# One of 27 gathered fields is fetched row by row from SP's queue

## The edit

In each of the first 15 tiles the last field of the order is no longer gathered by POOL. SP loads its 128 ids into registers, 16 at a time, and issues one transfer for each row; the row's two halves of 512 bytes go to places 144 floats apart, in one of two new buffers. The ids of these fields are loaded into SBUF ahead of it. The last unit's turn on PE waits for all 128 rows and turns them with the unit's gathered fields.

```diff
+SINGLE = 1
+AT_A_TIME = 16
+
+APART = P + 16
...
+def singles(t, n_tiles):
+    return 0 if t == n_tiles - 1 else SINGLE
...
-    n = n_fields - h
+    n = n_fields - h - singles(t, n_tiles)
...
+    single = of_tile[:, :, len(fields) - SINGLE:].transpose(2, 0, 1).reshape(-1, P)
...
+        single_rows = [sb(f"single_rows{u}", [P, SINGLE, DC, APART]) for u in range(2)]
+        single_ids = sb("single_ids", [TILES, SINGLE, P], I32)
...
+            def fetch_singles(t):
+                if t > 1:
+                    sp.wait_ge(ring_ready, DC * (use_no[t - 2, "c", UNITS - 1] + 1))
+                for f in range(SINGLE):
+                    first, count = sum(table_rows[:fields[N - SINGLE + f]]), table_rows[fields[N - SINGLE + f]]
+                    of_field = table[first:first + count, :]
+                    for p in range(0, P, AT_A_TIME):
+                        _, row_of = nc.values_load_multi_w_load_instructions(
+                            single_ids[t:t + 1, f, p:p + AT_A_TIME], engines=[mybir.EngineType.SP], min_val=0, max_val=count - 1,
+                            skip_runtime_bounds_check_because="an id is a row of its table")
+                        for a in range(AT_A_TIME):
+                            sp.dma_start(single_rows[t % 2][p + a:p + a + 1, f, :, 0:P],
+                                         of_field[bass.ds(row_of[a], 1), :].rearrange("r (c d) -> r c d", c=DC)
+                                         ).then_inc(singles_landed[t % 2], 16)
...
+            sp.dma_start(single_ids[:], ids_single).then_inc(single_ids_landed, 16)
             load_hot_ids(1)
...
+            sp.wait_ge(single_ids_landed, 16)
             for t in range(TILES):
+                if singles(t, TILES):
+                    fetch_singles(t)
                 if t + 2 < TILES:
                     sp.wait_ge(one_hot_made, max(made_by(t, h) for h in range(hots(t, TILES))))
                     load_hot_ids(t + 2)
...
                 pe.wait_ge(rows_landed[n % ROWS], landed_count(n))
+                come = [rows[n % ROWS][:, a, :].rearrange("p (c d) -> p c d", c=DC) for a in range(len(slots))]
+                if k == UNITS - 1 and singles(t, TILES):
+                    pe.wait_ge(singles_landed[t % 2], 16 * P * SINGLE * (t // 2 + 1))
+                    come += [single_rows[t % 2][:, f, :, 0:P] for f in range(SINGLE)]
                 for c in range(DC):
                     ring_free(use, c)
-                    for a in range(len(slots)):
-                        last = pe.transpose(ring_ps[use % RING][:, c, a, :], rows[n % ROWS][:, a, c * P:(c + 1) * P], ident[:])
+                    for a, field in enumerate(come):
+                        last = pe.transpose(ring_ps[use % RING][:, c, a, :], field[:, c, :], ident[:])
                     last.then_inc(ring_ready, 1)
...
+                if k == UNITS - 1:
+                    slots = range(slots[0], N)
```

More of the change, by code:

```diff
@@ L118, in lay_out_ids @@
     looked_up = of_tile[:, :, :HOT].transpose(0, 2, 1).reshape(-1, P)
-    return np.ascontiguousarray(np.concatenate([gathered, looked_up]), dtype=np.int32)
+    single = of_tile[:, :, len(fields) - SINGLE:].transpose(2, 0, 1).reshape(-1, P)
+    return np.ascontiguousarray(np.concatenate([gathered, looked_up, single]), dtype=np.int32)
 def first_rows(_, table_rows, fields):
@@ L158, in dlrm_tower @@
     cold_no = {unit: n for n, unit in enumerate(cold)}
-    assert all(max(map(len, of_tile)) <= FG and of_tile[-1][-1] == N - 1 for of_tile in units_of)
+    assert all(max(map(len, of_tile)) <= FG and of_tile[-1][-1] == N - 1 - singles(t, TILES) for t, of_tile in enumerate(units_of))
     assert sorted(uses) == sorted([(t, "c", k) for t, k in cold]
@@ L242, in dlrm_tower @@
         rows_landed = [sem(f"rows_landed{r}") for r in range(ROWS)]
+        single_ids_landed = sem("single_ids_landed")
+        singles_landed = [sem(f"singles_landed{u}") for u in range(2)]
         ring_ready = sem("ring_ready")
@@ L287, in dlrm_tower @@
         ids_cold = ids[0:n_rows, :].rearrange("(p a) b -> p (a b)", p=P).rearrange("p (t f) -> p t f", f=N)
-        ids_hot = ids[n_rows:, :].rearrange("(t h) s -> t (h s)", h=HOT)
+        ids_hot = ids[n_rows:n_rows + TILES * HOT, :].rearrange("(t h) s -> t (h s)", h=HOT)
+        ids_single = ids[n_rows + TILES * HOT:, :].rearrange("(f t) s -> t f s", f=SINGLE)
         @block.sync
```

## The computation

```python
# 2048 samples, 32 fields; a table has 1000, 1250 or 12500 rows of 256 float32
e = jnp.stack([tbl_f[ids[:, f]] for f in range(32)], axis=1)      # [2048, 32, 256]
iu, ju = jnp.triu_indices(32, k=1)
z = jnp.einsum('bnd,bmd->bnm', e, e)[:, iu, ju]                   # 496 dot products
h = jnp.concatenate([z, dense_ctx], axis=1)                       # [2048, 512]
h = jnp.maximum(h @ W_top1 + b_top1, 0.0)
h = jnp.maximum(h @ W_top2 + b_top2, 0.0)
y = h @ W_top3
```

## Baseline

| | before |
|---|---|
| time, median of 3 runs | 590.68 us (588.98 to 593.0) |
| profiled execution, its own time | 590.6 us |
| span of the profile | 588.5 us |
| PE busy (weight loads beside it) | 534.4 us, 91% (495.3 us) |
| POOL busy | 423.2 us, 72% |
| DVE, ACT busy | 293.4 us, 161.2 us |
| POOL's gathers | 433, mean 975 ns |
| packets of POOL's queue, of SP's queue | 20784 (34.2% of 16 DMA engines), 8837 (7.5%) |
| the chain that ended last | PE 66%, POOL 15%, DMA 9%, issue 6% |

### One profiled run, no edit

The page is one execution under the profiler, slowest core; times in us unless marked ns, Lnnn a source line. Parts: engine busy times, 40 slices in busy tenths (PEclk is TensorE's granted clock), DMA queues, the critical chain, the costliest instruction groups (busy, mean ns, idle before and its releaser), DMA issues.

```text
span 588.5 us, 29291 instructions
## 1 busy us (share of the span) xinstructions
PE 534.4 (91%) x13555; PEld 495.3 (84%) x13555; DVE 293.4 (50%) x945; ACT 161.2 (27%) x324; POOL 423.2 (72%) x440
## 2 busy tenths in 40 slices
PE   0356999999999999999999999998999999999996
PEld 0346888999999998999899898988989998899885
DVE  3768564463636545463745446364454635451222
ACT  3364123232222222222222222221222222221221
POOL 6878777777777777777777777777777777777700
PEclk9998999999999999999999999999999999999998
DMA  8994434343343434343343434344343433333300
GB/s 208 271 280 134 132 105 128 109 125 112 106 130 109 132 105 130 111 128 106 110 126 109 130 104 132 106 112 127 107 128 111 130 106 109 108 105 110 109 5 3
DMA packets 29742, 71.29 MB, mean 121 GB/s; under 512 B 10049, under 2 KB 10449, under 8 KB 29621
## 3 DMA queue, kind: packets, MB, share of 16 engines
q0 software_dynamic: 20784, 56.78, 34.2%
q1 hardware_dynamic: 8837, 12.64, 7.5%
HBM read 69.38 MB, written 0.01 MB: 118 GB/s over the span
## 4 chain that ended last, share of the span: by engine, by line
PE 66%; POOL 15%; DMA 9%; issue 6%; DVE 4%; ACT 1%; SPq 0%; POOLq 0%
PE ring_ps L378 24%; POOL rows L347 15%; PE dots_ps L398 14%; PE ring_ps L365 14%; DMA rows<-in_table,ids_all 8%; PE feat_ps L419 8%; PE hid_ps L431 3%; DVE one_hot L508 1%; DVE turned L515 1%; PE feat_ps L410 1%; DVE squares L529 1%; DVE parts L518 1%; PE ring_ps L449 0%; PE dots_ps L449 0%; DVE turned L499 0%
## 5 line engine op out<-in xcount | busy, mean ns | idle before, releaser
L347 POOL DMA_INDIRECT rows<-in_table,ids_all x433 | 422.4, 975 | 133.8 <-issue 120.4
L378 PE MATMUL ring_ps<-one_hot,parts 125*128 125x128 bf16 x3792 | 227.7, 221 | 6.7 <-DVE turned L499 6.7
L378 PEld LDWEIGHTS ring_ps<-one_hot,parts 125*128 125x128 bf16 x3792 | 221.0, 99 | 8.5 <-issue 7.6
L499 DVE COPY turned<-ring_ps 128x128 f32<-128x128 f32 (+2 forms) x207 | 108.7, 531 | 188.6 <-PE ring_ps L365 105.2
L499 ACT COPY turned<-ring_ps 128x128 f32<-128x128 f32 (+2 forms) x207 | 107.6, 522 | 336.3 <-PE ring_ps L365 184.2
L365 PE MATMUL ring_ps<-ident,rows 128*128 128x128 f32 x866 | 125.0, 286 | 39.1 <-DMA rows<-in_table,ids_all 38.5
L508 DVE TENSOR_SCALAR one_hot<-hot_ids,row_no 125x128 bf16<-125x128 int32 (+1 forms) x600 | 128.1, 299 | 61.5 <-PE ring_ps L378 61.5
L365 PEld LDWEIGHTS ring_ps<-ident,rows 128*128 128x128 f32 x866 | 95.7, 144 | 47.9 <-DMA rows<-in_table,ids_all 27.9
L398 PEld LDWEIGHTS dots_ps<-turned 128*32 128x32 f32 x8192 | 91.4, 110 | 25.9 <-issue 11.7
L398 PE MATMUL dots_ps<-turned 128*32 128x32 f32 x8192 | 110.5, 200 | 2.5 <-ACT turned L499 1.2
L419 PE MATMUL feat_ps<-feats,w_sb 128*128 128x128 f32 x480 | 60.5, 279 | 0.0
(11 more groups left out here) (34 smaller groups left out, 64.6 us busy)
## 6 DMA issues: line engine op xcount, KB each, us to landing
rows<-in_table,ids_all POOLq DMA_INDIRECT x433
hot_ids<-in_ids SPq DMA_DIRECT2D x16, 320.0 KB, 4.0
turned<-in_table SPq DMA_DIRECT2D x5, 896.0 KB
w_sb<-in_W_top SPq DMA_DIRECT2D x1, 1024.0 KB
turned<-in_table SPq DMA_DIRECT2D x5, 104.0 KB
w_sb<-in_W_top SPq DMA_DIRECT2D x1, 512.0 KB
ids_all<-in_ids SPq DMA_DIRECT2D x1, 240.0 KB, 13.3
dense_sb<-in_dense_ctx SPq DMA_DIRECT2D x1, 128.0 KB, 19.6
```

What stands on the lines that cost most here:

```text
L347: pool.indirect_dma_start(rows[n % ROWS][:, a, :], None, table, bass.IndirectOffsetOnAxis(ap=ids_all[:, t, f:f + 1], axis=0),).then_inc(ro ...
L378: last = pe.matmul(ring_ps[use % RING][:, c, 0, :], parts[:, x, h, v, c * P:(c + 1) * P], one_hot[:, v, h, :], start=(v == 0 and x == 0), ...
L499: copy(turned[t % 2][:, c, samples, slots[0]:slots[-1] + 1], ring_ps[use % RING][:, c, 0:len(slots) // fields_in, :].rearrange("p a (f s) ...
```

## Expected

The prediction took SP's queue to bound the kernel: 39 us until its first loads end, 15 tiles of 57 us and a tail of 54 us sum to 948 us. It predicted 940 us, range 790 to 1090.

## Timing with the edit

Run time went up by 198.7%.

The kernel takes three times as long: 1764.43 us median (1763.61 to 1765.45) against 590.3 us before (four runs of each), ratio 2.9874 (95% interval 2.9765 to 2.9983). The profiled execution took 1763.61 us, with a span of 1761.8 us.

What follows compares the result with a forecast made beforehand.

Steps and rivals of the forecast that it cites:

- SP becomes the bottleneck and sets the period; two buffers do not hide a rate: SP's queue: about 57 us a tile against a period of 34; the look-ahead of two buffers hides only latency.
- 39 and 54 us for the ends: Start and end of the kernel: SP's first loads until 39 us, tail of about 54 us after tile 14's last row.
- An issue costs 0.36 us whatever it moves: SP's queue: 128 issues at 0.36 us are 46 us a tile, 51 us with the gap.
- Loads of ids and address arithmetic cost 3 to 10 us a tile, a guess: SP's queue: ids into registers and address arithmetic, shown by no row, allowed 3 to 10 us a tile.
- the forecast of 57 us for a tile: SP's time a tile: 128 issues with gaps, 51 us, plus id loads and address arithmetic.
- Relieving POOL of one gather is worth about 5 us, since PE is full: POOL saves 1.25 us a tile, but PE stays filled, so roughly 5 us come back over 15 tiles.
- The way to not slower: SP keeps up if two-element issues take 0.2 us or less: about 584 us; chances faster 0.06, within 1% 0.05.

## Review

### Why the prediction was wrong

The main cause of the outcome is that SP must issue 128 transfers a tile one after another, at 0.75 us each and with eight loads of ids of about 1.49 us: 110.7 us a tile where the kernel before took some 34, and 15 tiles of it are 1660 of the 1762 us. When as many bytes (neighbouring rows) came in one transfer a tile the kernel took 577.22 us, and with 32 single rows a tile, each one run, and the other 96 rows in one transfer 579.67 us: the loss lies in the number and the form of the single transfers. What failed in the prediction is the price of a row on SP's queue, in two terms of the sum.

- *SP becomes the bottleneck and sets the period; two buffers do not hide a rate.* Right. SP's queue waits for nothing between tiles, PE and POOL stand idle, and the time is first fetch + 15 periods + tail (37.2 + 15 x 110.7 + 61.2 = 1759 us, of a span of 1761.8 us); the prediction had 39 and 54 us for the ends.
- *An issue costs 0.36 us whatever it moves.* This is one of the two terms that were mis-sized. It was read from the smallest issues before, transfers to 128 partitions, and taken as a price for any form. The new issue measured 0.562 us, 26 us a tile more. The form matters: the same row as one run of 1 KB took 0.225 us (1084.81 us for the kernel), as sixteen elements 0.507 us (1647.37 us). The address doesn't: with the rows fixed instead of looked up by id it was 0.558 us.
- *Loads of ids and address arithmetic cost 3 to 10 us a tile, a guess.* This is the other mis-sized term. With fixed rows, and so without both, the kernel took 1271.72 us, so they cost 33 us a tile: eight loads of about 1.49 us are 12 us, and two register instructions and their gaps stretch each row from 0.60 to 0.75 us, 19 us more. Small things multiplied by 128 needed a bound as careful as that of the issue.
- Together the two terms are some 26 + 31 - 6 = 51 of the 54 us by which the forecast of 57 us for a tile was too low; the rest lies around the hot ids and the loads. So the forecast of 940 us was far too low, in the right direction.
- *Relieving POOL of one gather is worth about 5 us, since PE is full.* The direction was right and the size too small: with one transfer a tile in place of POOL's gather 12 us came back (589.74 to 577.22 us). PE was full in the one 34 us stretch that was read, but over 160 to 500 us it was busy 331.42 us of 340, and 339.82 us once POOL had one gather less. PE's waits for gathered rows fell from 38.5 to 29.3 us. One period alone had hidden this.
- *The way to not slower: an issue of two elements at 0.2 us or less with its address.* It didn't occur. Two elements issued in 0.562 us; the best form tried, one run, in 0.225 us, and with arithmetic and loads a tile still took about 65 us (1084.81 us for the kernel).

### What to carry to other kernels

Before work is moved from one gather instruction to single transfers, count the instructions that the new queue must issue in a period, with register loads and arithmetic, and compare the sum with the period: here 128 x 0.75 us against 34 us. A queue's idle time is worth only as many issues as fit in it. With 32 one-run rows a tile the kernel took 579.67 us, less than the 589.74 us before, though it left the other 96 rows without their ids; 128 one-run rows took 1084.81 us. Keep each small transfer one contiguous run: splitting the row in two elements cost 0.34 us an issue. With 32 such rows a tile PE's dot products were spread out besides, and the kernel took 638.37 us.

### What was not expected of the hardware

- The issue of a 1 KB row on SP's queue: 0.225 us as one run, 0.562 us as two elements, 0.507 us as sixteen. A transfer of 96 rows took 0.33 us with one run a row and 0.65 us with two, with as many completions either way; why the second run costs so much is not shown.
- Beside the two-element transfers PE's dot products, small matmuls of 200 ns that overlap, were busy 136.1 us instead of 110.5 us, with 32 such rows a tile; with 128 a tile, back to back from fixed rows, they were busy 155.5 us. With 32 one-run rows it was 110.0 us, with 128 rows of sixteen elements 128.3 us.
- A load of 16 ids into registers took 1.49 us (median) with 128 two-element transfers a tile, 1.24 us with 128 one-run transfers and 0.99 us with 128 of sixteen elements; with 32 two-element transfers it took 1.25 us. Why isn't shown.
